# Transformer block after a conditioned rotation: norm dealt over four slots, exp's table loaded earlier, late maxima through another bank, fc2's bias added on GpSimd

### What does this kernel compute?

```python
U, _ = jnp.linalg.qr(P)
R = _rotation(cond, W, b)                      # expm of a 64x64 skew matrix
x = x + ((x @ U) @ R - (x @ U)) @ U.T          # written as einsums in the source
ada = jax.nn.silu(c) @ ada_w + ada_b
shift_msa, scale_msa, gate_msa, shift_mlp, scale_mlp, gate_mlp = jnp.split(ada, 6, axis=1)
h = _modulate(_layernorm(x), shift_msa, scale_msa)
# attention: 16 heads of 18 features; for each token over its heads:
attn = softmax(einsum('nthd,ntkd->nthk', q * 18 ** -0.5, k))
out = einsum('nthk,ntkd->nthd', attn, v)
out = out.transpose(0, 2, 1, 3).reshape(n, t, d)
x = x + gate_msa * (out @ proj_w + proj_b)
m = _modulate(_layernorm(x), shift_mlp, scale_mlp)
x = x + gate_mlp * (gelu(m @ fc1_w + fc1_b) @ fc2_w + fc2_b)
```

### What does the change do?

Four parts. The norm of chunk n + 2 is split: variance and square root in slot 8 of chunk n, the five small operations in slot 9, two scaled copies each in slots 10 and 11. A one-element exponential is put into slot 25 of qkv on ScalarE; the first unit's scores are issued ahead of the first group of V, and its exponential ahead of the copies of that group. The transposes of the maxima for the last two chunks are issued after the values' matmuls, the first of them into a bank of V. The bias of fc2 is no longer multiplied on TensorE: it is loaded on all 128 partitions once attention's values are done, multiplied by the gate on GpSimd, and added there to each tile of X once the norm's copy of that tile has been read.

```diff
@@ -160,10 +158,13 @@
...
         YT = big[:, 2 * (NF + 1) * CH:2 * (NF + 1) * CH + 6 * D].rearrange("p (a n) -> p a n", a=6)
+        B2ALL = big[:, 12288:12288 + D]
+        GB2 = big[:, 12288 + D:12288 + 3 * D].rearrange("p (b n) -> p b n", b=B)
         vd = nc.dram_tensor("skew_entries", [B, NSKEW], F32, kind="Internal").ap()
...
         in_p, in_c, in_w, in_br, in_ada, in_adab = (sem(n) for n in ("in_p", "in_c", "in_w", "in_br", "in_ada", "in_adab"))
+        in_b2, x_bias = sem("in_b2"), sem("x_bias")
         in_wq, in_wp, in_w1, in_w2 = (sem(n) for n in ("in_wq", "in_wp", "in_w1", "in_w2"))
@@ -297,10 +298,11 @@
...
         LATER = {st: 1 for st in range(16)}
-        ROWS_LATER = {8: 2, 16: 3}
+        ROWS_LATER, ROWS_BANK = {8: 2, 16: 3}, {8: VB[0], 16: MXB[0]}
         PAIRED = 18
...
         GATE_AT = 1
+        EXP_TABLE_AT = 2 * NQ + 1
         NSLOT = 6 * 2 * NCH + 7 + 4
@@ -354,7 +356,6 @@
...
             sp.dma_start(SW2, fc2_w.rearrange("(b p) n -> p b n", p=P)).then_inc(in_w2, 16)
-            sp.dma_start(SB2[:, :], fc2_b.rearrange("(a n) -> a n", a=1)).then_inc(in_w2, 16)
 
@@ -378,6 +379,10 @@
...
                 max_row(n)
+
+            sp.wait_ge(pv_ready, UNITS)
+            src = bass.AP(tensor=fc2_b.tensor, offset=fc2_b.offset, ap=[[0, P], [1, D]])
+            sp.dma_start(B2ALL, src).then_inc(in_b2, 16)
 
@@ -429,7 +434,6 @@
...
                 chain(pool.tensor_tensor(SELV[:, :], SELV[:, :], ident[:, j:j + DH], ALU.add))
-            chain(pool.memset(FOUR[:, :], FINE))
 
@@ -442,13 +446,10 @@
...
                 pool.tensor_tensor(dst[r, 4, :], src[r, 2, :], dst[r, 4, :], ALU.add).then_inc(weights, 1)
-            pool.wait_ge(in_w2, 32)
+            pool.wait_ge(in_w2, 16)
             chain(pool.tensor_scalar(SW2, SW2, FINE, None, ALU.mult))
...
             pool.tensor_tensor(W2[:, 1], SW2, W2[:, 0], ALU.subtract).then_inc(weights, 1)
-            chain(pool.tensor_scalar(SB2[:, :], SB2[:, :], FINE, None, ALU.mult))
-            chain(pool.tensor_copy(B2[:, 0], SB2[:, :]))
-            pool.tensor_tensor(B2[:, 1], SB2[:, :], B2[:, 0], ALU.subtract).then_inc(weights, 1)
 
@@ -465,6 +466,14 @@
...
                 pool.tensor_tensor(X[:, t, :], X[:, t, :], YT[:, t % 6, :], ALU.add).then_inc(x_mid, 1)
+
+            pool.wait_ge(in_b2, 16)
+            for b in range(B):
+                chain(pool.tensor_scalar(GB2[:, b, :], GATE[:, 1, b, :], FINE * FINE, None, ALU.mult))
+                chain(pool.tensor_tensor(GB2[:, b, :], GB2[:, b, :], B2ALL, ALU.mult))
+            for t in range(NT):
+                pool.wait_ge(xn_main, TPC * (NCH + t // TPC) + t % TPC + 1)
+                pool.tensor_tensor(X[:, t, :], X[:, t, :], GB2[:, t // 8, :], ALU.add).then_inc(x_bias, 1)
 
@@ -692,8 +701,6 @@
...
                     pe.wait_ge(mx_used, s_)
-                if s_ == 24:
-                    pe.wait_ge(mr_ready, 1)
                 for g in range(4):
@@ -832,6 +839,8 @@
...
                 pe.wait_ge(vg_ready, min(w + 2, UNITS // 4))
+                if w == 1:
+                    pe.wait_ge(mr_ready, 1)
                 if w:
@@ -843,21 +852,20 @@
...
             pe.wait_ge(cast_done, 3 * NCH)
+            pe.wait_ge(col_done, JOB[(NCH - 1, 2, 3)] + 1)
+            scores(0)
             pe.wait_ge(col_done, len(jobs))
...
             for st in range(UNITS + 3):
-                if st < UNITS:
+                if 1 <= st < UNITS:
                     scores(st)
-                    if st in ROWS_LATER:
-                        max_turn(MXB[0], ROWS_LATER[st]).then_inc(mr_psum, 1)
-                    if st not in ROWS_LATER:
-                        for s_ in later(st):
-                            maxima(s_)
+                for s_ in later(st):
+                    maxima(s_)
                 if 1 <= st <= UNITS:
...
                 if st in ROWS_LATER:
-                    for s_ in later(st):
-                        maxima(s_)
+                    pe.wait_ge(vg_ready, st // 4 + 1)
+                    max_turn(ROWS_BANK[st], ROWS_LATER[st]).then_inc(mr_psum, 1)
                 if st % 4 < 2 and 4 <= st // 4 + 1 < UNITS // 4:
@@ -907,17 +915,15 @@
...
                 if c_ == 0:
-                    pe.wait_ge(weights, 8)
+                    pe.wait_ge(weights, 7)
                 g = GT[c_ % 2]
...
                 cols = slice(P * j, P * j + P)
-                for half in range(2):
-                    pe.matmul(YB[t % 2][:, 0:D], FOUR[:, :], B2[:, half, :], start=(half == 0), stop=False)
                 for f in range(NF):
                     for a_, w_ in ((0, 0), (1, 0), (0, 1)):
-                        mm = pe.matmul(YB[t % 2][:, 0:D], g[:, a_, f, cols], W2[:, w_, f, :], start=False, stop=(f == NF - 1 and w_ == 1))
+                        mm = pe.matmul(YB[t % 2][:, 0:D], g[:, a_, f, cols], W2[:, w_, f, :], start=(f == 0 and a_ + w_ == 0), stop=(f == NF - 1 and w_ == 1))
                 mm.then_inc(fc2_ready, 1)
@@ -1061,8 +1067,10 @@
...
                     fill_out(FG + 1 + gu - GATE_AT)
-                if m == NQ - 1 and n + 2 < NCH:
+                if m == 2 * TPC and n + 2 < NCH:
                     norm_root(n + 2)
+                if gu == EXP_TABLE_AT:
+                    act.activation(primed[:, :], lowrow[:, :], ACT.Exp)
 
@@ -1092,13 +1100,14 @@
...
 
-            v_out(0)
             for st in range(UNITS + 1):
...
                     exponentials(st)
+                if st == 0:
+                    v_out(0)
                 if st in ROWS_LATER:
                     act.wait_ge(mr_psum, ROWS_LATER[st] - 1)
-                    act.mul(MRT[:, ROWS_LATER[st], :], MXB[0][0:64, 0:P], 1.0 / MROW).then_inc(mr_ready, 1)
+                    act.mul(MRT[:, ROWS_LATER[st], :], ROWS_BANK[st][0:64, 0:P], 1.0 / MROW).then_inc(mr_ready, 1)
                 if st < DVE_AT:
@@ -1240,12 +1249,16 @@
...
 
+            def norm_var(q):
+
+                l, t0, k = NORMS[q]
+                dve.wait_ge(bn_s, 2 * (NT * l + t0 + k))
+                dve.tensor_scalar(ST[:, l, 0, t0:t0 + k], MV[:, l, t0:t0 + k, 1], EPS, None, ALU.add).then_inc(stats, 1)
+
             def norm_scales(q):
...
                 s_ = ST[:, l, :, t0:t0 + k]
-                dve.wait_ge(bn_s, 2 * (NT * l + t0 + k))
-                dve.tensor_scalar(s_[:, 0, :], MV[:, l, t0:t0 + k, 1], EPS, None, ALU.add).then_inc(stats, 1)
                 dve.wait_ge(root2, q + 1)
@@ -1259,14 +1272,16 @@
...
 
-            def source(n, l):
+            def source(n, l, tiles=range(TPC)):
 
...
                     dve.wait_ge(tr_ready, 3 * n - 3)
-                for j in range(TPC):
+                for j in tiles:
                     t = TPC * (n % NCH) + j
...
                                       ALU.subtract, ALU.mult).then_inc(xn_main, 1)
+                if tiles[-1] < TPC - 1:
+                    return
                 dve.wait_ge(xn_main, TPC * (modulated(n) + 1))
@@ -1313,6 +1328,7 @@
...
                 stat(0, t)
+            norm_var(0)
             norm_scales(0)
@@ -1322,6 +1338,7 @@
...
                 rotated(t)
+            norm_var(1)
             norm_scales(1)
@@ -1346,9 +1363,13 @@
...
                     rotated(TPC * (n + 2) + m // 2)
-                if m == NQ - 1 and n + 2 < NCH:
-                    norm_scales(n + 2)
-                    source(n + 2, 0)
+                if n + 2 < NCH:
+                    if m == 2 * TPC:
+                        norm_var(n + 2)
+                    if m == 2 * TPC + 1:
+                        norm_scales(n + 2)
+                    if m in (2 * TPC + 2, 2 * TPC + 3):
+                        source(n + 2, 0, (range(0, 2), range(2, 4))[m % 2])
 
@@ -1360,7 +1381,7 @@
...
                 if w == 0:
-                    dve.wait_ge(weights, 8)
+                    dve.wait_ge(weights, 7)
                 for c_ in range(2):
@@ -1410,6 +1431,7 @@
...
                     if t == 2 * TPC + 2:
+                        norm_var(NCH)
                         norm_scales(NCH)
@@ -1418,6 +1440,7 @@
...
             source(2 * NCH + 1, 1)
+            norm_var(NCH + 1)
             norm_scales(NCH + 1)
@@ -1443,6 +1466,7 @@
...
                 dve.wait_ge(y_mul, t + 1)
+                dve.wait_ge(x_bias, t + 1)
                 dve.tensor_tensor(YT[:, t % 6, :], YT[:, t % 6, :], X[:, t, :], ALU.add).then_inc(y_ready, 1)
```

More of the change, by code:

```diff
@@ L59, in build @@
         o += 6 * D
-        SB2 = big[0:1, o:o + D]
-        assert o + D <= 22528 - 3 * B * T
+        assert o <= 22528 - 3 * B * T
         XT = big[:, 22528 - 3 * B * T:22528].rearrange("p (b t) -> p b t", b=3)
@@ L70, in build @@
         W2 = sb("W2", [P, 2, NF, D], F16)
-        B2 = sb("B2", [1, 2, D], F16)
         GATE = sb("GATE", [P, 2, B, D])
@@ L98, in build @@
         lowrow = sb("lowrow", [P, 1])
+        primed = sb("primed", [P, 1])
         TWO = part(R, R)
@@ L130, in build @@
         BN = sb("BN", [P, 2, 6])
-        FOUR = sb("FOUR", [1, P], F16)
```

### Where does the old version spend its time?

One profiled execution on the slowest core, in us unless ns is written; L12 is line 12 of the kernel. 1 busy time (PEld: TensorE's weight loads), 2 busy tenths in 40 slices (PEclk: granted clock), 3 DMA queues, 4 the chain that ended last, 5 costly groups with the idle time before them and its releaser, 6 DMA issues.

```text
span 460.4 us, 11312 instructions
## 1 busy us (share of the span) xinstructions
PE 421.1 (91%) x4607; PEld 272.7 (59%) x4607; DVE 286.1 (62%) x804; ACT 222.8 (48%) x463; POOL 89.2 (19%) x108
## 2 busy tenths in 40 slices
PE   8999999999879998999877998778499999999987
PEld 4766656665556766766555665556245665656554
DVE  3698855675775656477556666567888355554522
ACT  3245533432448886977876675533355332331200
POOL 5059999960000000000000000024300000000000
PEclk9999999999999998999978899999979999999999
DMA  6997000000000000000000000000000000000001
GB/s 170 303 305 213 3 4 1 3 1 2 0 1 1 1 2 2 1 2 4 4 3 4 3 4 4 3 0 1 3 0 1 13 27 13 27 13 28 27 26 40
DMA packets 7784, 14.55 MB, mean 32 GB/s; under 512 B 2540, under 2 KB 6097, under 8 KB 7606
## 3 DMA queue, kind: packets, MB, share of 16 engines
q1 hardware_dynamic: 7732, 13.82, 10.0%
HBM read 11.37 MB, written 2.38 MB: 30 GB/s over the span
## 4 chain that ended last, share of the span: by engine, by line
PE 74%; DVE 12%; ACT 9%; issue 5%; ACTq 0%; DVEq 0%
PE psum L902 12%; PE psum L920 12%; PE psum L473 10%; PE psum L749 6%; PE psum L573 3%; DVE MX L1292 3%; PE psum L828 2%; ACT scratch L1014 2%; PE psum L735 2%; PE psum L652 2%; PE psum L674 2%; PE psum L699 2%; PE psum L585 2%; PE psum L529 2%; ACT big L1046 1%
## 5 line engine op out<-in xcount | busy, mean ns | idle before, releaser
L902 PE MATMUL psum<-scratch,W 128*128 128x512 f16 (+1 forms) x252 | 60.4, 390 | 2.7 <-DVE scratch L1287 2.7
L920 PE MATMUL psum<-W,big 128*128 128x288 f16 x432 | 55.7, 286 | 0.0
L467 POOL TENSOR_TENSOR X<-X,big 128x288 f32<-128x288 f32 x16 | 12.6, 796 | 216.1 <-DVE big L1408 215.0
L1127 ACT ACTIVATE big<-psum 128x512 f32<-128x512 f32 x36 | 21.4, 598 | 68.1 <-PE psum L902 68.0
L473 PE MATMUL psum<-ident 128*128 128x320 f32 (+2 forms) x138 | 50.6, 451 | 0.0
L749 PE MATMUL psum<-WQ,scratch 128*128 128x288 f16 (+1 forms) x336 | 49.3, 289 | 1.3 <-DVE scratch L1287 1.1
L920 PEld LDWEIGHTS psum<-W,big 128*128 128x128 f16 x432 | 41.0, 98 | 13.7 <-issue 3.8
L1292 DVE TENSOR_REDUCE MX<-psum 128x8 f32<-128x1024 f32 x32 | 39.0, 1220 | 15.8 <-PE psum L699 15.5
L1014 ACT ACTIVATE scratch<-psum,MOD 128x512 f32<-128x512 f32 (+3 forms) x48 | 34.2, 772 | 20.0 <-PE psum L674 7.1
L902 PEld LDWEIGHTS psum<-scratch,W 128*128 128x128 f16 (+1 forms) x252 | 25.1, 100 | 30.1 <-issue 3.0
L1432 DVE TENSOR_SCALAR big<-big 128x512 f16<-128x512 f32 x36 | 15.3, 424 | 43.9 <-ACT big L1127 43.8
(11 more groups left out here) (212 smaller groups left out, 780.9 us busy)
## 6 DMA issues: line engine op xcount, KB each, us to landing
X<-in_x_dram SPq DMA_DIRECT2D x4, 576.0 KB, 16.0
out_dram<-big SPq DMA_DIRECT2D x16, 144.0 KB, 1.7
big<-in_L_cond_W_dram SPq DMA_DIRECT2D x1, 2268.0 KB
big<-in_L_cond_ada_w_dram SPq DMA_DIRECT2D x2, 864.0 KB, 18.6
stage<-in_L_cond_fc_w_dram SPq DMA_DIRECT2D x1, 1296.0 KB
big<-in_L_cond_fc_w_dram SPq DMA_DIRECT2D x1, 1152.0 KB
stage<-in_L_cond_qkv_w_dram SPq DMA_DIRECT2D x1, 864.0 KB
big<-in_L_cond_fc_w_dram SPq DMA_DIRECT2D x3, 144.0 KB
```

Source lines behind the costliest of these rows:

```text
L902: mm = pe.matmul(FB[idx % 3], W1[0:r, w_, P * m:P * m + P], HT[0:r, n % 2, a_, :], start=(p_ == 0), stop=(p_ == 6))
L920: mm = pe.matmul(YB[t % 2][:, 0:D], g[:, a_, f, cols], W2[:, w_, f, :], start=False, stop=(f == NF - 1 and w_ == 1))
L1127: act.activation(G32[:, idx % 2, :], FB[idx % 3], ACT.Gelu, scale=1.0 / (FINE * FINE)).then_inc(gelu_sb, 1)
```

### What were the times without the change?

| | before |
|---|---|
| median of 3 runs, us | 464.35 (461.89 to 473.4) |
| the profiled execution, us | 462.08 |
| its span, us | 460.4 |
| PE busy | 421.1 us (91%) |
| DVE busy | 286.1 us (62%) |
| ACT busy | 222.8 us (48%) |
| POOL busy | 89.2 us (19%) |
| PE busy, 108 to 168 us (qkv) | 55.11 of 60 us |
| PE busy, 228 to 298 us (attention) | 57.76 of 70 us, granted clock 0.90 |
| PE busy, 325 to 460 us (MLP) | 125.18 of 135 us, granted clock 0.97 |

### What happened to the run time?

Run time went down by 2.5%.

| | before | after |
|---|---|---|
| median, us | 463.12 of 4 runs (461.48 to 473.4) | 450.82 of 4 runs (448.61 to 464.45) |
| ratio, 95% interval | | 0.9748 (0.9698 to 0.9797) |
| span of the profiled execution, us | 460.4 | 449.0 |
| PE busy, us | 421.1 | 411.7 |
| DVE busy, us | 286.1 | 293.4 |

The kernel got 2.5% faster. VectorE has no more instructions than before (804 in both) and yet 7.3 us more busy time. That is the first sign that something was paid for.

A forecast was written before the change was run, and what follows sets the result against it. TensorE was taken to bound the kernel, almost without a gap in the MLP. The terms 5.6 + 2.5 + 2.2 + 2.2 = 12.5 us led from 464.35 to about 451.8 us, with a range of 446.5 to 457.5 us.

The forecast's parts named there:

- four gains: Over the whole kernel: 5.6 us for fc2's bias, 2.5 for attention's start, 2.2 for the norm, 2.2 for the late maxima.
- the judgement that GpSimd's adds cost nothing: In the MLP: adds off the path cost nothing back, each waiting for a tile normalised long before its result is needed.
- The gain from taking the bias matmuls off TensorE: In fc2: a bias pair is pure queue time, 0.35 us beside each tile's 3.41 us; 16 tiles make 5.6 us.
- strongest rival: In the MLP: GpSimd's 16 adds slow VectorE through common memory access, gelu's halves come late; about 462 us, within 2% 0.22.
- The new start of attention: At attention's start: first V group's copies, 0.71 us, and table load, 1.28 us, leave the chain; 2.5 us gained.
- Dealing the norm over four slots of qkv: In qkv before 185 us: most of a 2.7 us loss goes, as VectorE is half idle in those slots; 2.2 us gained.
- Moving the late transposes of the maxima behind the values' matmuls: In attention, 246 to 250 us: gap shrinks by 1.5 us, clock returns 1 us more; 2.2 us after a discount.

### Why was the prediction right in the total, and where its terms were off?

The prediction gave 451.8 us and the kernel took 450.82 us. It rested on four gains, together 12.5 us, and on the judgement that GpSimd's adds cost nothing. The total was right partly by luck, because errors of both signs cancel. Between the two profiled spans qkv and attention gave 0.9 us more than forecast (7.8 against 6.9 us). The bias gave 1.6 us more (7.2 against 5.6 us), and 3.3 us of the MLP's gain were lost again where the forecast had taken off nothing. With 0.3 us more ahead of qkv that makes 11.4 us where 12.5 us was forecast; the medians lie 12.3 us apart.

Main cause. TensorE bounds the kernel, and it lost less time in two ways. The profiled span fell by 11.4 us. Of these, 7.8 us are gaps and stretches of lower clock that went away at three handovers, 2.4 us in qkv and 5.4 us in attention, less 0.3 us ahead of qkv. The other 3.9 us are the MLP. There fc2's bias left TensorE's queue in a stage without gaps: a tile of fc2 with its two bias matmuls held TensorE for 0.35 + 3.41 us and now for 3.31 us, 7.2 us over 16 tiles. The rest of that was lost again, most of it in the opening of the MLP. With the bias put back on TensorE alone the kernel took 455.21 us.

The gain from taking the bias matmuls off TensorE, forecast at 5.6 us, was mis-sized: it counted the two bias matmuls and not the 0.10 us by which they lengthened the group behind them.

The step that failed is the one that set the adds' cost to zero. It argued that VectorE kept its usual durations beside GpSimd's adds in the projection stage. That was read from the product of a PSUM bank and the gate (0.44 us there, 0.45 us in the MLP) and taken to hold for all of VectorE's operations. It doesn't: the norm's four scaled copies from memory to memory took 3.39 us beside the adds and 1.42 us without, and an operation of 0.69 us that makes one float16 half of a gelu block took 1.17 us. The prediction had named this as its strongest rival and then dismissed it by a row of the wrong kind of operation. The trace of the kernel before already held rows of the right kind, in the same projection stage (GpSimd's two adds there, and two like subtractions of VectorE from memory to memory):

```profile
329.39 1.73 POOL L467 TENSOR_TENSOR X<-X,big 128x288 f32<-128x288 f32 x2 [1.96 <-DVE big L1408]
330.75 0.92 DVE L1287 TENSOR_TENSOR scratch<-scratch 128x512 f16<-128x512 f32 x1
331.91 0.69 DVE L1287 TENSOR_TENSOR scratch<-scratch 128x512 f16<-128x512 f32 x1 [0.24 <-ACT scratch L1014]
```

The subtraction that began while GpSimd was still adding took 0.92 us, the next one 0.69 us. So VectorE did not keep all of its usual durations there. The adds began just where VectorE prepares the norm of the second batch. ScalarE takes the square root of that norm ahead of the first gelu, so the gelu came late and fc1 stood still for 2.3 us. The opening of the MLP, from the first fc1 matmul to the first fc2 product, took 23.5 us. With the bias back on TensorE it took 19.8 us, and with all adds kept but spread over gelu's blocks 19.3 us. About 1.7 us of that cost is not the wait but a lower clock behind it (a mean of 0.75 from 334 to 338 us): three kernels with the same adds in the same place, and one of the other parts undone, waited 1.8 to 2.0 us at full clock and had an opening of 21.8 us. The Trainium skill, in "SBUF — State Buffer", section "Who interferes with whom", names these kinds of operation: `tensor_scalar` and `copy` in a 2-port mode contend with GpSimd, and so does any VectorE operation with two SBUF inputs beside a GpSimd instruction that reads SBUF, while one with at most one SBUF input outside those modes does not. This case's traces agree: from 0.42 to about 1.0 us for `tensor_scalar`, from 0.69 to 1.17 us for the operation with two SBUF inputs, and 0.44 us unchanged for a product with one input in PSUM. In which mode the first kind ran no trace here shows.

Holding the adds back to the end of the norm did not help: the copies recovered, the operations that split gelu's blocks into halves were stretched instead, and the opening stayed at 23.8 us. What helps is to put the adds where VectorE has slack. With the adds spread over gelu's blocks two runs took 446.98 and 447.69 us, close to two runs without any add (446.67 and 446.69 us), whose output lacks the bias.

The new start of attention (exp's table loaded in qkv, the first scores and the first exponential ahead of the first V group) was forecast at 2.5 us and came out at 2.0 us net: 2.9 us in attention, as undoing it showed, less 0.9 us in qkv, where the table load of 1.28 us went onto the chain again. It had been taken as free there. This part is not visible in the total, since the kernel without it took 450.25 us; only the stages show it.

Dealing the norm over four slots of qkv, forecast at 2.2 us, came out at 2.4 us: with the burst put back in one slot, the gap of 2.0 us and the lower clock behind it returned.

Moving the late transposes of the maxima behind the values' matmuls, the first into another bank, was forecast at 2.2 us and was worth 2.2 us when undone alone. In the kernel before the gap was followed by a longer stretch at the lower clock, so the comparison of the two traces gives up to 0.3 us more for attention as a whole (5.4 us against 2.9 + 2.2 us).

### What carries over to other kernels?

When work is moved to GpSimd, ask of each VectorE operation beside it where its inputs lie, and look for a row of that same kind of operation beside a busy GpSimd, before you call the move free. Then place the moved work where VectorE has slack, in small pieces behind a semaphore that VectorE raises, and not as a burst as soon as its data is there. And price a matmul with few contraction rows by the change of the whole group around it, not by its own piece in the chain.

### What did the runs show of the hardware that was not expected?

- The same gap does not always pull TensorE's clock down. The wait of 1.9 us ahead of the last chunk's fc2 stands in the kernel before, in the changed one and in the one with the bias back on TensorE. The clock stayed at 1.00 behind it in the first two and fell to a mean of 0.65 in the third (434 to 438 us). At the wait for the first gelu three kernels kept full clock behind 1.8 to 2.0 us (opening 21.8 us), and the changed kernel's profiled execution did not behind 2.3 us (mean clock 0.75 and then 0.83 from 334 to 342 us, opening 23.5 us). That difference of 1.7 us is nearly as large as a whole part of this change. The times may show it too: one run of the changed kernel took 448.61 us at a mean clock of 0.989, two others 450.71 (the profiled one) and 450.94 us at 0.984 and 0.985. What decides it was not tried.
- A pair of matmuls with one contraction row costs 0.45 us between full ones, of which 0.10 us falls on the 27 matmuls behind them (3.41 against 3.31 us).
- Which engine loses when VectorE and GpSimd meet depends on the operations. Beside the norm's scaled copies eight of GpSimd's adds took 6.36 us, 0.79 us each as in the projection stage, and only VectorE lost. Beside the operations that split gelu's blocks eight adds took 7.98 us, 1.0 us each, and both engines lost.
